# The up matrices of each tile's expert go through a ring and become TensorE's weights

**Profiler page.** The page is one execution under the profiler, slowest core; times in us unless marked ns, Lnnn a source line. Parts: engine busy times, 40 slices in busy tenths (PEclk is TensorE's granted clock), DMA queues, the critical chain, the costliest instruction groups (busy, mean ns, idle before and its releaser), DMA issues.

```text
span 868.9 us, 9173 instructions
## 1 busy us (share of the span) xinstructions
PE 713.8 (82%) x2486; PEld 360.2 (41%) x2486; DVE 697.8 (80%) x813; ACT 498.1 (57%) x988; POOL 400.4 (46%) x273
## 2 busy tenths in 40 slices
PE   4738669889987987998798799878887649999990
PEld 2413224444434443444344355333342326566560
DVE  4389999999999999899999989999963434544545
ACT  4586767777677777767777776755523322222220
POOL 2034564566457455645745564475560142333330
PEclk9669999999999999999999999999999679999996
DMA  7343554335344433535444453445475011111107
GB/s 206 69 124 109 142 123 101 120 108 149 100 118 130 106 120 108 138 98 127 124 116 111 110 141 99 120 124 136 112 230 194 6 49 34 44 38 37 44 22 200
DMA packets 69778, 95.36 MB, mean 110 GB/s; under 512 B 7072, under 2 KB 30832, under 8 KB 69728
## 3 DMA queue, kind: packets, MB, share of 16 engines
q1 hardware_dynamic: 67200, 89.57, 38.4%
q0 software_dynamic: 2528, 5.20, 1.7%
HBM read 84.57 MB, written 10.18 MB: 109 GB/s over the span
## 4 chain that ended last, share of the span: by engine, by line
PE 44%; DVE 28%; ACT 14%; issue 6%; POOL 4%; DMA 2%; SPq 1%; DVEq 0%; POOLq 0%; ACTq 0%
DVE hs L1299 13%; PE bank L589 8%; PE bank L668 8%; PE bank L756 8%; DVE bx L1290 8%; PE bank L770 5%; ACT da L989 5%; PE bank L654 3%; POOL hc L443 3%; PE bank L548 2%; PE bx L763 2%; DVE a_or_experts L1169 1%; PE bank L578 1%; ACT tmp_c L848 1%; SPq L287 1%
## 5 line engine op out<-in xcount | busy, mean ns | idle before, releaser
L443 POOL TENSOR_TENSOR hc<-hs,bcs 128x1024 f32<-128x1024 f32 x128 | 301.2, 2354 | 280.7 <-DVE bx L1290 260.9
L1299 DVE TENSOR_TENSOR_SCAN hs<-da,bx 128x1024 f32<-128x1024 f32 x128 | 292.3, 2284 | 3.2
L668 PE MATMUL bank<-hc,ident 128*128 128x512 f32 x512 | 246.2, 610 | 46.1 <-POOL hc L443 46.0
L989 ACT ACTIVATE da<-dt,neg_a 128x510 f32<-128x510 f32 x256 | 163.1, 708 | 10.4 <-DVE dt L1195 6.2
L668 PEld LDWEIGHTS bank<-hc,ident 128*128 128x128 f32 x512 | 94.3, 192 | 175.9 <-issue 103.0
L1290 DVE TENSOR_TENSOR bx<-keep,bcs 128x1024 f32<-128x1024 f32 x128 | 157.9, 1233 | 5.8 <-DVE hs L1299 0.5
L945 ACT ACTIVATE act_c<-bank 128x512 f32<-128x512 f32 x64 | 38.1, 595 | 80.0 <-PE bank L589 79.8
L492 POOL DMA_INDIRECT ys_rows<-hs,row_idx x39 | 38.0, 974 | 92.9 <-ACT number L1073 87.2
L453 POOL DMA_INDIRECT xs_rows<-h_tok,slot x32 | 39.2, 1226 | 67.1 <-DVE slot L1265 41.8
L1413 DVE COPY da<-bx 128x512 f32<-128x512 f32 x39 | 26.9, 691 | 42.1 <-PE bx L763 41.9
L1072 ACT ACTIVATE hs<-bx 128x128 f32<-128x128 f32 x39 | 10.8, 277 | 87.0 <-PE bx L752 87.0
(11 more groups left out here) (210 smaller groups left out, 1000.0 us busy)
## 6 DMA issues: line engine op xcount, KB each, us to landing
bcs<-bc_rows SPq DMA_DIRECT2D x128, 512.0 KB, 4.8
a_or_experts<-in_L_ffn_W SPq DMA_DIRECT2D x16, 256.0 KB, 5.7
hs<-xs_rows SPq DMA_DIRECT2D x39, 64.5 KB, 1.8
x_all<-in_L_attn_hidden_states SPq DMA_DIRECT2D x8, 256.0 KB, 5.3
bcs<-in_L_ffn_W SPq DMA_DIRECT2D x8, 256.0 KB, 5.8
keep<-ys_rows SPq DMA_DIRECT2D x8, 256.0 KB, 5.0
out<-x_all SPq DMA_DIRECT2D x8, 256.0 KB, 3.8
sh_rows<-sh_stage SPq DMA_DIRECT2D x7, 256.0 KB, 5.1
```

The lines of the kernel that those rows point to most:

```text
L443: pool.tensor_tensor(hc[:, n % RING_P], hs[:, n % RING_H], bcs[:, n % RING_C, 1].unsqueeze(1).broadcast_to([P, H, GT]), ALU.mult)\
L668: last = mm(Y[h][:, :], ident[:, :], hc[:, n % RING_P, h, :], start=False, stop=(n == NS - 1))
L989: last = f(da[:, n % RING_A, h, :, 1:S], dt[:, q, h, :].rearrange("p (b t) -> p b t", b=GB)[:, :, 1:S], ACT.Exp, scale=neg_a[:, h, n:n + 1])
L1299: dve.tensor_tensor_scan(hs[:, n % RING_H].rearrange("p h t -> p (h t)"), da[:, n % RING_A].rearrange("p h b t -> p (h b t)"), bx[:, :], 0 ...
```

**Old kernel.**

| What | Value |
|---|---|
| time, median of 3 runs | 877.8 us (876.19 to 878.27) |
| the profiled execution, its span | 870.63 us, 868.9 us |
| first tile's transposition starts | 711.47 us |
| second tile's transposition starts | 712.68 us |
| tables finished (the last write, L1395) | 702.25 us plus 0.22 us |
| last chain piece of L770 | 847.84 us plus 1.17 us |
| TensorE busy from 740 to 850 us | 107.84 of 110.00 us, granted clock 1.00 |
| DMA engines' share, traffic in that stretch | 0.12, 36 GB/s |
| VectorE, ScalarE, GpSimd busy there | 53.00, 29.53, 37.49 us |
| VectorE: copy of the transposed product (L1413) | 0.69 us each, 39 times |

**Task.**

```python
# INTER = 512, N_EXPERTS = 8, C = 128; x: (16, 256, 128), all float32
def geglu(x, w1, w2, w3):
    return gelu(x @ w1, approximate=False) * (x @ w2) @ w3
xf = x.reshape(-1, C)                       # 4096 tokens
shared = geglu(xf, w1s, w2s, w3s)
idx = argmax(xf @ Wg, axis=-1)
for e in range(N_EXPERTS):                  # W1, W2: (8, 128, 512), W3: (8, 512, 128)
    final = final + where((idx == e)[:, None], geglu(xf, W1[e], W2[e], W3[e]), 0.0)
return (shared + final).reshape(B, T, C)
```

**Change tried.** The two up matrices of a tile's expert (256 KB each) no longer lie in SBUF for all experts; they are fetched for each tile from DRAM into a ring of four places, where W2 lay. In the up products the matrix's 128x128 blocks are now the weights and the 128 tokens are streamed, four blocks for each matrix. The result has the hidden units on the partitions, so the product of the two is used as it is as the weights of the W3 product: the transposition in TensorE and VectorE's copy of it are gone. The first four places are filled when the tables are ready. SyncE refills a place when the W2 product that read it is done.

```diff
...
@@ -116,7 +116,8 @@
 
         SHARED = 2 * NE * FF
         shared = sb("a_or_experts", [P, SHARED])
-        e_w2 = shared[:, 0:NE * FF].rearrange("p (e f) -> p e f", e=NE)
+        RING_W = 4
+        e_w12 = shared[:, 0:RING_W * 2 * FF].rearrange("p (r k f) -> p r k f", r=RING_W, k=2)
         e_w3 = shared[:, NE * FF:2 * NE * FF].rearrange("p (e c d) -> p e c d", e=NE, c=FC)
         taken = [0]
 
...
@@ -353,7 +352,6 @@
 
             sp.wait_ge(s["u_ready"], G)
             for e in range(NE):
-                load(e_w2[:, e, :], io["L0_ffn_W2"][e, :, :], "late_experts_in")
                 load(e_w3[:, e, :, :], io["L0_ffn_W3"][e, :, :].rearrange("(c p) d -> p c d", p=P), "late_experts_in")
             sp.wait_ge(s["hc_done"], G * NS)
             shared_out(G - 2)
@@ -361,11 +359,17 @@
             sp.wait_ge(s["sh_out"], 16 * (G - 1))
             for j in range(G - 1):
                 load(y_rows[:, j * TG:(j + 1) * TG, :].rearrange("p t d -> p (t d)"), sh_rows[j], "sh_in")
-            for e in range(NE):
-                load(e_w1[:, e, :], io["L0_ffn_W1"][e, :, :], "experts_in")
-
+
+            def load_w12(k):
+                e = sp.value_load(exp_tab[0:1, k:k + 1], min_val=0, max_val=NE - 1)
+                positive(sp, s["up2_ps"], k - RING_W + 1)
+                for half, w in enumerate(("L0_ffn_W1", "L0_ffn_W2")):
+                    sp.dma_start(e_w12[:, k % RING_W, half, :], io[w][bass.ds(e, 1), :, :].rearrange("o p f -> (o p) f"))\
+                        .then_inc(s[f"w12_in{k % RING_W}"], 16)
 
             sp.wait_ge(s["tables"], 1)
+            for k in range(RING_W):
+                load_w12(k)
             sp.wait_ge(s["scattered"], 16 * NT)
             sp.wait_ge(s["tails_out"], 16 * NE)
             sp.wait_ge(s["zeros_out"], 16)
@@ -378,6 +382,8 @@
 
             for k in range(TILES):
                 load_tile(k)
+                if k >= RING_W:
+                    load_w12(k)
 
             for r in range(2):
                 sp.wait_ge(s[f"ys_out{r}"], 16 * ((TILES + 1 - r) // 2))
@@ -743,7 +749,7 @@
             c_shared(G - 1)
 
 
-            XT_B, PT_B, DOWN_B = bank[0], bank[1], bank[2]
+            XT_B, DOWN_B = bank[0], bank[2]
             UP1, UP2 = bank[3:5], bank[5:7]
 
             def e_transpose(k):
@@ -751,23 +757,18 @@
                 positive(pe, s["ext"], k)
                 pe.transpose(XT_B[:, 0:P], xt[:, k % U, 0:D], ident[:, :]).then_inc(s["xt_read"], 1)
 
-            def e_up(k, w, banks, done, freed, e):
+            def e_up(k, half, banks, done, freed):
                 positive(pe, s[freed], k - 1)
-                mm(banks[k % 2][:, :], ext[:, k % 2, :], w[:, bass.ds(e, 1), :].rearrange("p o f -> p (o f)"),
-                   start=True, stop=True).then_inc(s[done], 1)
-
-            def e_prod_t(k):
+                for f in range(FC):
+                    last = mm(banks[k % 2][:, f * P:(f + 1) * P], e_w12[:, k % RING_W, half, f * P:(f + 1) * P], ext[:, k % 2, :],
+                              start=True, stop=True)
+                last.then_inc(s[done], 1)
+
+            def e_down(k, e):
                 pe.wait_ge(s["prod_done"], k + 1)
-                positive(pe, s["prodt"], k)
-                for f in range(FC):
-                    last = pe.transpose(PT_B[:, f * P:(f + 1) * P], pe_[:, k % 2, f * P:(f + 1) * P], ident[:, :])
-                last.then_inc(s["prodt_ps"], 1)
-
-            def e_down(k, e):
-                pe.wait_ge(s["prodt"], k + 1)
                 positive(pe, s["yo"], k)
                 for f in range(FC):
-                    last = mm(DOWN_B[:, 0:D], pet[:, k % 2, f * P:(f + 1) * P],
+                    last = mm(DOWN_B[:, 0:D], pe_[:, k % 2, f * P:(f + 1) * P],
                               e_w3[:, bass.ds(e, 1), f, :].rearrange("p o d -> p (o d)"), start=(f == 0), stop=(f == FC - 1))
                 last.then_inc(s["down_ps"], 1)
 
@@ -780,24 +781,21 @@
                 if behind is not None:
                     e_transpose(behind)
                 pe.wait_ge(s["ext"], k + 1)
-                e_up(k, e_w1, UP1, "up1_ps", "gelu_done", expert[k])
+                pe.wait_ge(s[f"w12_in{k % RING_W}"], 32 * (k // RING_W + 1))
+                e_up(k, 0, UP1, "up1_ps", "gelu_done")
                 if behind is not None:
                     expert[behind] = expert_of(behind)
-                if before is not None:
-                    e_prod_t(before)
-                e_up(k, e_w2, UP2, "up2_ps", "prod_done", expert[k])
+                e_up(k, 1, UP2, "up2_ps", "prod_done")
                 if before is not None:
                     e_down(before, expert[before])
 
             pe.wait_ge(s["tables"], 1)
-            pe.wait_ge(s["experts_in"], 16 * NE)
-            pe.wait_ge(s["late_experts_in"], 32 * NE)
+            pe.wait_ge(s["late_experts_in"], 16 * NE)
             pe.wait_ge(s["base_ready"], G)
             expert[0] = expert_of(0)
             e_transpose(0)
             e_step(0, None, 1)
             turns(e_step)
-            e_prod_t(LAST)
             e_down(LAST, expert[LAST])
 
 
@@ -1405,12 +1403,8 @@
             def e_product(k):
                 dve.wait_ge(s["gelu_done"], k + 1)
                 dve.wait_ge(s["up2_ps"], k + 1)
-                positive(dve, s["prodt_ps"], k - 1)
+                positive(dve, s["down_ps"], k - 1)
                 tt(pe_[:, k % 2, :], gel[:, k % 2, :], bank[5 + k % 2][:, :], ALU.mult).then_inc(s["prod_done"], 1)
-
-            def e_prod_t(k):
-                dve.wait_ge(s["prodt_ps"], k + 1)
-                dve.tensor_copy(pet[:, k % 2, :], bank[1][:, :]).then_inc(s["prodt"], 1)
 
             def e_out(k):
                 dve.wait_ge(s["down_ps"], k + 1)
```

More of the change, by code:

```diff
@@ L67, in build @@
         names = (
-            "x_first_in", "x_rest_in", "cond_in", "wmod_in", "weights_in", "experts_in", "late_experts_in",
+            "x_first_in", "x_rest_in", "cond_in", "wmod_in", "weights_in", "late_experts_in",
             "pool_setup", "dve_setup", "zeros_out", "silu_c", "silu_ct_ps", "silu_ct", "mod_ps",
@@ L86, in build @@
             "e_dve", "tail_idx", "tails_out", "tables", *(f"xt_in{r}" for r in range(U)), "xt_read", "ext", "up1_ps", "up2_ps",
-            "gelu_done", "prod_done", "prodt_ps", "prodt", "down_ps", "yo", "numbered", "row_idx", "ys_out0", "ys_out1",
+            "gelu_done", "prod_done", "down_ps", *(f"w12_in{r}" for r in range(4)), "yo", "numbered", "row_idx", "ys_out0", "ys_out1",
             *(f"gathered{j}" for j in range(G)), "weighted", "final_sum", "out_done",
@@ L153, in build @@
         bcs = sb("bcs", [P, RING_C, 2, GT])
-        e_w1 = bcs[:, :, :, :].rearrange("p r k t -> p (r k t)").rearrange("p (e f) -> p e f", e=NE)
         hc = sb("hc", [P, RING_P, H, GT])
@@ L196, in build @@
         pe_ = ring2[:, 2 * FF:4 * FF].rearrange("p (r f) -> p r f", r=2)
-        pet = ring2[:, 4 * FF:6 * FF].rearrange("p (r f) -> p r f", r=2)
         bx = ctx.enter_context(nc.psum_tensor("bx", [P, H * GT], F32))
```

**Outcome.** Change in run time: -2.6%.

| | before | after |
|---|---|---|
| median | 877.0 us (874.75 to 878.27) | 854.84 us (848.75 to 856.81) |
| profiled execution | 870.63 us | 855.75 us |
| tables finished | 702.47 us | 707.48 us |
| first transposition starts | 711.47 us | 719.21 us |
| last W3 product starts | 847.84 us | 832.48 us |

The ratio is 0.9738, interval 0.9684 to 0.9793: 22 us less; the interval allows 18 to 28 us. The two profiled executions differ by 14.9 us only. The part up to the tables, in which the engines do the same work, took 5.0 us longer in the one profiled after the change, and the profiled execution of before is itself 6 us under its median.

A forecast was written before the change was run, and what follows sets the result against it. The prediction took TensorE to bound the expert stage and summed 877.8 - 13.3 (shorter turns) - 1.3 (tail) + 1 (first fill) = 864 us, with 855 to 875 us in 8 of 10 cases.

The forecast's parts named there:

- TensorE bounds the stage: Expert stage: TensorE is the limit, busy 107.84 of 110.00 us at full clock, with nothing else near its limit.
- Transposes and wait, 0.61 us a turn, go: Expert stage turn: removing four transposes (0.44 us) and the wait for VectorE's copy (about 0.17 us) takes away 0.61 us.
- A turn of 3.08 us: Expert stage: turn falls from 3.43 to 3.08 us with first weight loads exposed, saving 13.3 us over 38 turns.
- About 1 us for the first fill: Start of expert stage: filling the first four ring places after the tables, ahead of the first tile, costs about 1 us.
- SyncE has little to spare: SyncE's queue in the expert stage: issuing weight loads and token tiles needs some 3 us a turn.
- the way to a slower kernel: Expert stage: SyncE's issues or late weights set a 4 us turn, kernel about 899 us; chance of slower 0.17.
- The tail loses 1.3 us: End of expert stage: the last tile's tail loses about 1.3 us of transposing and copying.

**Why the forecast of 864 us was too high.**

The kernel took 854.84 us, 0.16 us under the forecast range of 855 to 875 us and 9 us under the forecast. The main cause of the 22 us gained is TensorE's shorter turn in the expert stage: 2.79 us instead of 3.43 us, 39 tiles, 0.64 x 38 = 24.3 us. With the new orientation alone, all matrices resident in SBUF and each tile's up matrices fixed in the program, the turn was 2.79 us as well and the kernel took 850.6 us; with the ring alone the turn was 3.45 us and the kernel took 878.94 us, 0.3% more than before.

- "TensorE bounds the stage": right for all but three turns. It is busy 79.06 of 80.00 us from 740 to 820 us, two of the three waits for a token tile included, and with the four transposes of the product put back into the change, 0.44 us together, the turn grew by 0.43 us and the kernel took 868.67 us.
- "Transposes and wait, 0.61 us a turn, go": right. With the transposes put back but not VectorE's copy, 0.44 of it came back.
- "A turn of 3.08 us": this is the step that failed. It charged a weight load in the open, 0.1 us, to each of the three groups of products, and some time for the register load. The sum of all instructions at 0.112 us each, 2.8 us, stood beside it in the same forecast and was what the chip did: 2.79 us. The load in the open that the old W3 product showed belonged to its wait for VectorE's copy, which the change takes away: with the wait, before and with the ring alone, the W3 product took 0.99 us, without it 0.89 or 0.90 us in the change, the orientation alone and the run with the transposes put back. By starts in the timeline: transposes 0.44, wait 0.17, W3 product with transposition 0.09 less, the two up products 1.78 instead of 1.72, together 0.64 us. The step undersized the gain by 0.29 us a turn, 11.0 us in all. The Trainium skill, page "TensorE: Matmul & The Clock Gate", section "Step-by-step: what each phase is for", says that TensorE pulls a weight load ahead of matmuls in flight, where the row groups don't conflict or the load goes to the background weight buffer. The trace agrees with the pull ahead: the W3 product's first load starts at 744.98 us, while the up products' last matmul runs, and its first matmul at 745.09 us.
- "About 1 us for the first fill": undersized. It was 2.7 us, and filling the places ahead of the tables took it away (9.09 us from tables to first transposition instead of 11.73). The forecast gave its 1 us without a working and had no term for what the 2 MB do to GpSimd's last scattered rows, which the stage waits for: 4.77 us to landing instead of 2.28. The Trainium skill, page "DMA: Bandwidth & Descriptors", section "Issuing engines are not separate DMA queues", says that transfers started by ScalarE, SyncE or GpSimd run on the same 16 DMA engines and interleave. The two landing times agree with it.
- "SyncE has little to spare": right. It needed 2.96 us a turn on average, less than the forecast turn of 3.08 us but more than the 2.79 us that TensorE took. So its lead shrank and three turns waited for token tiles, 2.0 us that the sum left out; a longer stage at this pace would be set by SyncE. That it would set a turn of 4 us, the way to a slower kernel, didn't happen.
- "The tail loses 1.3 us": oversized; the last two W3 products start 1.64 us apart (830.84 to 832.48) instead of 2.45 (845.39 to 847.84), 0.8 us less. The last one now waits 0.59 us for VectorE's copy of the result before it.

With the measured terms the sum is 877.0 - 24.3 - 0.8 + 2.7 + 2.0 = 856.6 us, within the interval of the measured ratio (849 to 859 us). The three smaller misses, 1.7 us of fill, 2.0 us of stalls and 0.5 us of tail, went against the large one and hid 4.2 us of it.

**What to carry to other kernels.**

Choose the orientation of a product by the layout in which its result is needed next: a matrix of 512 columns as 128x128 weights took 0.89 us against 0.86 us streamed, and it saved four transposes, a copy and the wait for it. Here the weight load seen in the open in front of a group of matmuls was part of the wait ahead of that group and went with it; where a change takes such a wait away, ask whether the load goes too. A ring that is refilled for each tile should be checked against the issuing queue's time per turn as well as against bandwidth, and its first fill kept away from the small transfers that the stage waits for.

**What was not expected of the hardware.**

Issuing the two 256 KB fetches took SyncE 0.81 us in most steps but up to 2.10 us in some, at a DMA share of 0.75; what holds the longer ones was not tried. The register load between short matmuls cost nothing that the trace shows. The part of the program ahead of the tables ended between 702.47 and 707.48 us in six profiled executions that do the same work there save for some loads, so a difference of up to 5 us between single executions can come from that part alone, and the parts have to be compared. The four with the ring ended it at 705.27 to 707.48 us, the two without at 702.47 and 704.84 us; that is too few to say whether the change lengthens it.

The first turns of the stage run at less than the full clock, after TensorE was idle for some 10 us. From the first transposition to the first W3 product the mean granted clock was 0.66 over 6.36 us with the change, after 12.53 us idle, and 0.55 over 7.71 us with the orientation alone, after 9.80 us idle. At the lower of the two levels, 1.2 GHz, eight up products took 1.71 us (715.21 to 716.92) instead of 0.89. In part for these 1.35 us the stage of the orientation alone, in which TensorE waits for no tile after the second, took 112.45 us (713.84 to 826.29), only 0.8 us less than with the change.
